# First experts prepared beside the last batch of an attention, and an attention's last projections done beside what follows

## Chip, cores and metric

The kernel runs on 1 core of one Trainium2 chip. The metric is the device time of one launch in microseconds (us). The kernel before took 3250.25 us, the median of 3 runs (3247.16 to 3252.86).

## The reference

Four layers over 16 sequences of 256 tokens with 128 channels. Layers 0 and 1 start with a wide attention (16 heads of 64); layers 1 and 2 have a narrow one (16 heads of 8); layers 0, 1 and 2 have experts.

```python
# x: (16, 256, 128); per layer: mod = silu(c) @ wmod -> sa, ca, ga, sb, cb, gb
h = layernorm(x) * (1 + ca) + sa
x = x + ga * attention_0(h)      # causal, rope, rmsnorm of q and k, 16 heads of 64
h = layernorm(x) * (1 + cb) + sb
x = x + gb * moe_0(h)            # 8 experts of 256, top 2, silu(g) * v
x = x + ga * attention_1(mod(x)) # relative-position bias, 16 heads of 64
x = x + gb * block_1(mod(x))     # narrow attention, 16 heads of 8, layernorm,
                                 # 8 experts of 256 (relu, top 2), layernorm
x = x + ga * attention_2(mod(x)) # causal, rope, 16 heads of 8
x = x + gb * moe_2(mod(x))       # 16 experts of 64 + shared, top 2 groups of 4, top 2 experts
x = x + ga * attention_3(mod(x)) # causal over 16 x 8
x = x + gb * mix_3(mod(x))       # r * (relu(k)^2 @ Wv), with the token before mixed in
```

## The kernel before

Each part of a layer is a stage, a function for every engine, and the stages stand one behind the other in the program of each engine. An attention goes through 16 batches of 256 tokens, the wide one by 8 pairs of heads for each, one pair a tick (128 ticks), the narrow ones in 128 ticks too; the experts go by chunks of 512 tokens, one expert a tick. Within a stage the ticks are pipelined: while one pair is scored, the one before is turned and the one before that multiplied by V, and layer norm and projections of the next batch are made in pieces beside it. Between most stages stands a fence: every engine drains and waits for the other three. Behind a fence the pieces of the first batch or chunk run as a prologue, one after the other. Ahead of two attentions (layer 1's wide one, layer 2's narrow one) there is no fence, and the experts before them host their prologue in their last ticks.

Of the kernel before, what the change touches and what calls it, by code (L numbers as in the profile page):

```python
# [8 lines left out]
F16 = mybir.dt.float16  # L9
# [48 lines left out]
class Prologue:  # L58
# [9 lines left out]
    ht_free: Callable = None  # L68

# [5 lines left out]
def program(nc, dr, out, stages=STAGES):  # L75
    ctx = ExitStack()
    with ctx:
        sem = lambda n: ctx.enter_context(nc.semaphore(n))
        NB = 48900
# [4 lines left out]
        top = [0]  # L84

# [44 lines left out]
        ld_bias = sem("ld_bias")  # L130
# [145 lines left out]
        def start_up():  # L276
            def sync(e):
# [11 lines left out]
                e.dma_start(mask16, dr["mask16"]).then_inc(ld_masks, 16)  # L289
                e.dma_start(TRI, dr["tri"]).then_inc(ld_tri, 16)  # L290
# [101 lines left out]
        def wide_attention(layer):  # L392
# [48 lines left out]
            last = 128 + 8  # L441
# [22 lines left out]
            def take_tick(t, a, b, u, ring=ring):  # L464

                for step, c in posts(t):
                    if step == "turn":
                        take(step, c)
                if 0 <= a < 16:
                    take("project", a, u, ring=ring)  # L470
                if causal and 0 <= b < 16:
                    take("turn", b, u, ring=ring)
                if 0 <= b < 16 and u in v_at:
                    take("v", b, v_at.index(u), ring=ring)
                for step, c in posts(t):
                    if step in ("c0", "c1"):
                        take(step, c)
                if norm_at(a, u):
                    take("ln", (a + 1) // 2, ring=ring)
# [166 lines left out]
            def tensor(e):  # L646
# [10 lines left out]
                for t in range(last):  # L657
# [9 lines left out]
                    if 0 <= t - 2 < 128:  # L667
                        value(e, t - 2)

# [121 lines left out]
            def vector(e):  # L791
# [16 lines left out]
                for t in range(last):  # L808
# [14 lines left out]
                    vector_squares(e, a, u)  # L823

# [33 lines left out]
            def scalar_extra(e, a, b, u):  # L858
                if 0 <= b < 16 and u in v_at[1::2]:
                    scalar_v(e, b, v_at.index(u))  # L860
                if norm_at(a, u):
# [4 lines left out]
                    elif c == 0 and hosted:  # L866
                        prologue.ht_free(e)
# [25 lines left out]
            def scalar(e):  # L893
# [7 lines left out]
                for t in range(last):  # L901
# [10 lines left out]
                    if 0 <= t - 2 < 128 and t % 2 == 1:  # L912
# [5 lines left out]
                        act(e, OT[c % 6], banks[4].rearrange("p (j t) -> p j t", j=2), ACT.Copy).then_inc(chunk_out, 1)  # L918

# [47 lines left out]
            def gpsimd(e):  # L967
                if causal:
                    begun(lambda *at: gpsimd_tick(e, *at))
                for t in range(last):  # L970
                    gpsimd_tick(e, t, t // 8 + ahead, t // 8 + 1, t % 8)

            def sync(e):
# [5 lines left out]
                for b in range(16):  # L979
# [11 lines left out]
                    if causal and b == 14:  # L991
                        s = slots["turn", 15, 7]
                        e.wait_ge(s.full, s.n)
                        e.dma_start(WF[:, 0:dr["wf0"].shape[1]], dr["wf0"]).then_inc(ld_wf, 16)

            prologue = Prologue(8, lambda i: hosted_step(i, lambda *at: take_tick(*at, ring=BK[6:8])),
                                tensor_hosted,
                                lambda e, i: hosted_step(i, lambda *at: vector_prepare(e, *at)),
                                lambda e, i: hosted_step(i, lambda *at: scalar_prepare(e, *at)),
                                lambda e, i: hosted_step(i, lambda *at: gpsimd_tick(e, *at)), nothing)  # L1000
            yield prologue
# [4 lines left out]
            for t in range(last):  # L1006
                take_tick(t, t // 8 + ahead, t // 8 + 1, t % 8)
            yield Stage(tensor, vector, scalar, gpsimd, sync)
# [32 lines left out]
        def moe(k, E, X1=None):  # L1041
# [3 lines left out]

            pairs = k == 2
            top[0] = base + (12288, narrow_written, 0)[k]
            own, own_g = Own(sem(f"moe_v{k}")), Own(sem(f"moe_g{k}"))
            SG = [alloc(512) for _ in range(0 if k == 1 else 3)]
            H = [alloc(512) for _ in range(4 if pairs else 6)]  # L1050
            nr = 3 if pairs else 2
            HTS = HT + [alloc(512) for _ in range(nr - 2)]
            ACC = [alloc(512).rearrange("p (i c) -> p i c", i=4) for _ in range(2)]
            CMB = [alloc(64) for _ in range(nr)]
            CTT = [alloc(512) for _ in range(nr)]
            w1, w2 = alloc(1024), alloc(1024)
            gl, gp, gk, sm = alloc(64), alloc(64), alloc(64), alloc(96)
# [6 lines left out]
            else:  # L1064
# [3 lines left out]
                CB = [alloc(4096).rearrange("p (u t) -> p u t", u=8) for _ in range(nr)]  # L1068
            sc, gr, gt = alloc(16), alloc(256), alloc(256)
# [31 lines left out]
            prologue = [(c, p) for c in range(ahead) for p in pieces + (["spread"] if pairs else [])]  # L1101
# [37 lines left out]
            def tensor_piece(e, c, p):  # L1139
# [3 lines left out]
                elif p == "x1":  # L1143
                    u = slots["x1", c]
                    bk = fill(e, u)
                    for i in range(4):
# [36 lines left out]
            def tensor_down(e, t):  # L1183
                c, u = t // nunit, t % nunit
                if pairs:
                    bk = banks[4 + c % 2]
                    if u == 0:
                        v = slots["spread", c]
                        e.wait_ge(v.free, v.n)
                        if c >= 2:  # L1190
                            e.wait_ge(gated, d0 + 4 * c - 4)
                        for i in range(4):
# [16 lines left out]

            def tensor(e):  # L1210
# [183 lines left out]

            def vector(e):
                e.wait_ge(ld_wf, 16 * (k + 1))
                e.wait_ge(ld_tri, 16)
                if pairs:
                    for i in range(nr):
                        e.memset(CTT[i][0:32, :], 1.0).then_inc(own.sem, own.up())  # L1400
                    e.wait_ge(own.sem, own.n)
                e.wait_ge(ld_gf, 16 * (k + 1))
                for c, p in prologue:
                    vector_piece(e, c, p)
                for t in range(T + 2):
# [7 lines left out]
                    if t == modulated_at:  # L1413
                        modulation.vector(e, slots["gates",], slots["shifts",])
                    if guest and 0 <= t - guests_at < guest.steps:
# [3 lines left out]
            def scalar_piece(e, c, p):  # L1419
                s = c % nr  # L1420
                if p in ("turn", "x1"):
                    if c >= nr:
                        v = slots["g" if k == 1 else "v", nunit * (c - nr) + nunit - 1, nf - 1]
                        e.wait_ge(v.full, v.n)
                    if p == "turn":
# [23 lines left out]

            def scalar(e):  # L1450
                e.wait_ge(ld_wf, 16 * (k + 1))
                for c, p in prologue:
                    scalar_piece(e, c, p)
                for t in range(T):
# [3 lines left out]
                    if t == modulated_at - 1:  # L1458
                        modulation.scalar(e)
                    if guest and 0 <= t - guests_at < guest.steps:  # L1460
# [20 lines left out]

            def gpsimd(e):
                if X1 is None:
                    for c, p in prologue:
                        if p == "stats":
                            norm.rstd(e, c)
                for t in range(T + 2):
                    if t >= 2 and (t - 2) % nunit == nunit - 1:
                        gpsimd_finish(e, (t - 2) // nunit)
                    if t < T:  # L1490
                        for c, p in steps(t):
                            if p == "stats":
                                norm.rstd(e, c)
                    if guest and 0 <= t - guests_at < guest.steps:
# [19 lines left out]
            def sync(e):  # L1514
                for c in range(8):
# [7 lines left out]
            guest = yield None  # L1523
            for c, p in prologue:
                take_piece(c, p)
            for t in range(T + 2):
# [11 lines left out]
                if t == modulated_at:  # L1538
                    take("m", "gates")
                    take("m", "shifts")  # L1540
                if guest and 0 <= t - guests_at < guest.steps:
                    guest.take(t - guests_at)
            if guest:
# [4 lines left out]
                guest.ht_free = ht_free  # L1548
            yield Stage(tensor, vector, scalar, gpsimd, sync)
# [11 lines left out]
        top[0] = base  # L1561
        X1A = alloc(4096)
        QKB = [alloc(512) for _ in range(2)]
        REST = alloc(512)
        PARTS = [alloc(768).bitcast(BF16).rearrange("p (a t) -> p a t", a=3) for _ in range(2)]
        stacks = lambda: alloc(1024).bitcast(BF16).rearrange("p (j t) -> p j t", j=8)
        QST, KST = [stacks() for _ in range(2)], [stacks() for _ in range(2)]
        VR = [alloc(288 + 24) for _ in range(4)]
        VB = [v[:, 0:288].rearrange("p (t h d) -> p t h d", t=2, h=16) for v in VR]
        HT3 = alloc(512)  # L1570
        narrow_written = top[0] - base
# [9 lines left out]
        stack_top = top[0]  # L1581
# [104 lines left out]
        def narrow_attention(k):  # L1686
# [7 lines left out]
            top[0] = stack_top  # L1694
# [5 lines left out]
            if k == 1:  # L1700
# [4 lines left out]
                bqs = alloc(1)  # L1705
# [30 lines left out]
            last = 128 + 24  # L1736

            def steps(t):
# [12 lines left out]
            of_chunk = ["stats0", "stats1", "normed0", "normed1", "turn"]  # L1751
# [5 lines left out]
            def hosted_step(i):  # L1757

                return [[(0, "stats0"), (0, "stats1")], [(0, "normed0"), (0, "normed1")], [(0, "turn")],
# [113 lines left out]
            def tensor_hosted(e, i):  # L1873
                if i == 3:
# [3 lines left out]

            def tensor(e):
                if not hosted:  # L1880
                    e.wait_ge(ld_wi, 16)
                    for b, piece in prologue:
                        tensor_piece(e, b, piece)
                for bank, n in settled:
                    e.wait_ge(bank.free, n)
                for t in range(last):
# [15 lines left out]
                    for b, piece in steps(t):  # L1902
                        tensor_piece(e, b, piece)

# [120 lines left out]
            def vector_hosted(e, i):  # L2025
                if i == 0:
                    e.wait_ge(ld_wa, 64)
                    e.tensor_copy(W, w16).then_inc(widened, 1)
                    ones_vector(e)
                for b, piece in hosted_step(i):  # L2030
                    vector_piece(e, b, piece)

            def vector(e):
                if not hosted:
                    e.wait_ge(ld_wi, 16)
                    e.tensor_scalar(bqs, bq, 8.0 ** -0.5, None, ALU.mult).then_inc(bias_scaled, 1)
                    ones_vector(e)
                pads_vector(e, False)
                if not hosted:
                    for b, piece in prologue:  # L2040
                        vector_piece(e, b, piece)
                for t in range(last):
                    if t < 128:
                        rowmax(e, t)
                    if t:
                        for step, b in posts(t - 1):
                            vector_post(e, step, b)
                        for b, piece in steps(t - 1):
                            vector_piece(e, b, piece)

            def scalar_piece(e, b, p):
                if p == "turn":
# [4 lines left out]
                    elif c == 0 and hosted:  # L2057
                        hosting.ht_free(e)
# [8 lines left out]
            def scalar_hosted(e, i):  # L2067
                for b, piece in hosted_step(i):
                    scalar_piece(e, b, piece)

            def scalar(e):
                if hosted:
                    e.wait_ge(gated, 32 * k)
                else:
# [780 lines left out]
```

## Time and profile before

| | |
|---|---|
| median of 3 runs | 3250.25 us |
| the profiled execution | 3244.65 us, its span 3242.9 us |
| mean granted TensorE clock | 0.952 |
| TensorE matmul busy | 2817.1 us (87%) |
| VectorE busy | 2159.6 us (67%) |
| ScalarE busy | 1693.9 us (52%) |
| GpSimd busy | 1044.4 us (32%) |
| chain that ended last | PE 53%, DVE 18%, POOL 13%, issue 10% |

PE is TensorE's matmuls, PEld its weight loads, DVE VectorE, ACT ScalarE and POOL GpSimd; times in a trace are counted from the start of the span. The wide attention of layer 0 ends at about 700 us, that of layer 1 at about 1710 us, layer 1's narrow attention at about 2030 us and layer 2's at about 2640 us. "Idle before" and the waits name what ended an engine's idle time; "issue" in the chain is time for which the profile shows no wait. The granted clock is a share of 2.4 GHz: 0.50 is 1.2 GHz.

### The profile page before, as it was taken

The numbers are of one execution on the slowest core, as the hardware profiler recorded it, in microseconds if no ns is written. First come the engines' busy times: TensorE is split into PE (matmuls) and PEld (weight loads), VectorE is DVE, ScalarE is ACT, GpSimd is POOL, SyncE is SP. The second block draws the span as 40 slices with busy tenths as digits, with TensorE's granted clock in tenths as the row PEclk, the third lists the DMA queues.
The fourth block names the chain that finished last, engine by engine and source line by source line (L and its number), as shares of the span: only waits on it lengthen the run. The fifth ranks groups of instructions, "written<-read, shape, count | busy, mean of one in ns | idle before, by whom it ended". The sixth has DMA issues, their size and how long they took to land.

```text
span 3242.9 us, 68936 instructions
## 1 busy us (share of the span) xinstructions
PE 2817.1 (87%) x25404; PEld 1887.0 (58%) x25404; DVE 2159.6 (67%) x5846; ACT 1693.9 (52%) x4067; POOL 1044.4 (32%) x1444
## 2 busy tenths in 40 slices
PE   5999999959999999999984998899699957995885
PEld 2666666646666666666762554566566634553663
DVE  5888888736666566666653886444577748874657
ACT  2887877833333577776761666233245532322553
POOL 5778888610000011111113453112323301003322
PEclk8999999979999999999996999899899979997998
DMA  2111111140000011111114442000244413424640
GB/s 96 28 28 28 28 28 28 28 145 1 14 1 1 19 28 33 35 28 28 28 28 133 132 131 73 1 14 1 64 139 117 127 42 64 86 53 133 170 133 27
DMA packets 189693, 188.14 MB, mean 58 GB/s; under 512 B 14272, under 2 KB 165888, under 8 KB 188592
## 3 DMA queue, kind: packets, MB, share of 16 engines
q1 hardware_dynamic: 189360, 183.73, 21.6%
q8 instruction: 205, 3.36, 0.4%
q14 instruction: 128, 1.05, 0.1%
HBM read 130.36 MB, written 53.31 MB: 57 GB/s over the span
## 4 chain that ended last, share of the span: by engine, by line
PE 53%; DVE 18%; POOL 13%; issue 10%; ACT 2%; DMA 2%; SPq 1%; POOLq 0%; DVEq 0%; ACTq 0%
PE pb L168 48%; POOL big L960 3%; POOL big L934 3%; DVE big L1944 2%; PE pb L612 2%; POOL big L925 1%; POOL big L926 1%; DVE big L234 1%; SPq L1630 1%; POOL big L946 1%; DVE big L184 1%; ACT big L165 1%; DVE big L2384 1%; POOL big L194 1%; DVE big L775 1%
## 5 line engine op out<-in xcount | busy, mean ns | idle before, releaser
L168 PE MATMUL pb<-big 128*128 128x128 f32 (+13 forms) x20220 | 2532.9, 332 | 217.5 <-DVE big L1944 53.2
L168 PEld LDWEIGHTS pb<-big 128*128 128x128 f32 (+5 forms) x20220 | 1576.3, 146 | 970.1 <-issue 528.7
L165 ACT ACTIVATE big<-pb 128x512 f32<-128x512 f32 (+7 forms) x1444 | 827.1, 618 | 582.9 <-PE pb L168 316.9
L165 ACT ACTIVATE big<-pb,big 128x512 f32<-128x512 f32 (+2 forms) x504 | 308.2, 631 | 793.9 <-PE pb L168 576.5
L1944 DVE TENSOR_REDUCE big<-pb 128x4 f32<-128x1024 f32 (+1 forms) x256 | 278.2, 1087 | 117.5 <-PE pb L168 114.7
L179 POOL TENSOR_TENSOR big<-big 128x128 f32<-128x128 f32 x224 | 99.6, 460 | 673.2 <-DVE big L176 672.9
L883 ACT ACTIVATE big<-big 128x256 f32<-128x256 f32 x512 | 253.9, 497 | 71.9 <-DVE big L780 69.9
L883 ACT ACTIVATE big<-pb,big 128x128 f32<-128x128 f32 (+1 forms) x512 | 255.2, 512 | 63.4 <-DVE big L760 63.2
L960 POOL TENSOR_TENSOR big<-big 128x512 f32<-128x512 f32 x128 | 159.2, 1271 | 341.7 <-DMA big<-recip 341.7
L775 DVE CUSTOM_DVE_ANT_0 big<-pb,big 128x256 f32<-128x256 f32 x512 | 186.6, 421 | 93.5 <-PE pb L168 93.1
L1372 DVE SCALAR_TENSOR_TENSOR big<-pb,big 128x128 f32<-128x128 f32 x512 | 144.0, 344 | 149.4 <-PE pb L168 149.4
L1350 DVE SCALAR_TENSOR_TENSOR big<-pb,big 128x512 f32<-128x512 f32 x200 | 148.6, 749 | 90.8 <-PE pb L168 63.9
L192 POOL TENSOR_SCALAR big<-big 128x4 f32<-128x4 f32 (+1 forms) x104 | 25.7, 247 | 497.4 <-DVE big L187 497.4
L612 PEld LDWEIGHTS pb<-big 64*128 64x128 f32 x3584 | 146.9, 139 | 61.1 <-ACT big L883 42.3
L934 POOL TENSOR_TENSOR big<-big 128x32 f32<-128x32 f32 x32 | 174.1, 5441 | 2.7
L612 PE MATMUL pb<-big 64*128 64x64 f32 x3584 | 155.6, 223 | 18.9 <-ACT big L883 18.9
L686 DVE TENSOR_TENSOR big<-pb,big 128x512 f32<-128x512 f32 x256 | 164.0, 681 | 11.9 <-PE pb L168 10.6
L822 DVE COPY big<-pb 128x384 f32<-128x384 f32 (+1 forms) x256 | 157.0, 613 | 3.2 <-PE pb L612 2.7
L2384 DVE TENSOR_REDUCE big<-pb 128x8 f32<-128x1024 f32 x64 | 78.3, 1224 | 83.3 <-PE pb L168 83.2
L245 PE MATMUL pb<-big 128*128 128x128 f32 x256 | 47.6, 317 | 97.6 <-DVE big L234 89.9
L176 DVE TENSOR_TENSOR big<-pb,big 128x128 f32<-128x128 f32 x128 | 34.8, 288 | 138.9 <-PE pb L168 134.4
L925 POOL TENSOR_TENSOR big<-big 128x256 f32<-128x256 f32 x128 | 82.1, 642 | 108.4 <-DVE big L686 104.9
(136 smaller groups left out, 2315.7 us busy)
## 6 DMA issues: line engine op xcount, KB each, us to landing
big<-parts SPq DMA_DIRECT2D x96, 512.0 KB, 4.1
parts<-big SPq DMA_DIRECT2D x384, 96.0 KB, 2.3
big<-recip SPq DMA_DIRECT2D x64, 512.0 KB, 6.5
big<-comb SPq DMA_DIRECT2D x32, 512.0 KB, 8.3
parts<-big SPq DMA_DIRECT2D x192, 64.0 KB, 2.1
big<-gates SPq DMA_DIRECT2D x8, 1024.0 KB, 6.1
big<-in_wa SPq DMA_DIRECT2D x2, 2048.0 KB, 12.4
big<-in_wf SPq DMA_DIRECT2D x1, 3156.0 KB, 15.0
```

Of the source, the lines that this page charges most:

```text
L165: return e.activation(o, i, f, bias=bias, scale=scale)
L168: return e.matmul(o, l, r_, start=start, stop=stop, skip_group_check=True)
L612: t = e.transpose(banks[2 * (p % 2) + half][:, 64 * at:64 * at + 64], PS[p % 2][rows, i, 128 * blk:128 * blk + 128], IDF[rows, rows])
L686: t = e.tensor_tensor(h3(D), h3(bk), TAB[:, 2 * qk + kk, tile, :].unsqueeze(1).to_broadcast([128, 8, 64]), ALU.mult)
L775: t = e.tensor_tensor_reduce(ps[:, i, x], banks[2 * (p % 2) + i][:, x], U[:, 2 * j + i, 128 - 128 * qt:384 - 128 * qt], 1.0, -3.0e38, ALU. ...
L822: e.tensor_copy(*turned_out(t - 1, 0)).then_inc(even_out, 1)
L883: t = e.activation(ps, banks[2 * s + i][:, at:at + w] if causal else ps, ACT.Exp, bias=NM[s][:, m:m + 1], scale=rstd_q(b)[:, qt, h:h + 1] ...
L934: e.tensor_tensor(half, half, HALF, ALU.pow).then_inc(rms_made, 1)
L960: e.tensor_tensor(OT[k % 6], OT[k % 6], R[:, 2 * i:2 * i + 2, :], ALU.mult).then_inc(chunk_scaled, 1)
L1350: e.scalar_tensor_tensor(out=H[n % hn], in0=bk[:, :], scalar=B2[:, nf * u + f:nf * u + f + 1], in1=sg, op0=ALU.add, op1=ALU.mult).then_inc ...
L1372: x = e.scalar_tensor_tensor(out=ACC[s][:, i, :], in0=bk[:, 128 * i:128 * i + 128], scalar=CMB[s][:, E * i + u:E * i + u + 1], in1=ACC[s][ ...
L1944: e.tensor_reduce(m[:, :, 0:n, jj], two[:, :, 0:width].rearrange("p e (q x) -> p e q x", q=n), AXX, ALU.max, negate=True).then_inc(maxed, 1)
```

## The change

Four fences go: between layer 0's wide attention and its experts, between layer 1's wide and narrow attention, between that and the experts of layer 1, and between layer 2's narrow attention and its experts. Each stage now gives two guests: a start (its prologue in steps), hosted by the last ticks of the stage before, and a tail, hosted by the first ticks of the stage behind. The wide attention's loop ends with tick 129 in place of 135, and the scaling and output projection of its last batch are the tail's four steps; the narrow one's loop ends with tick 136 in place of 151. The starts of experts run from tick 120 (layer 0, 7 steps, a step a tick), 126 (layer 1, 9 steps) and 116 (layer 2, 19 steps, two chunks), the start of the narrow attention from tick 112 (12 steps). The guests' banks come from a ring of two banks of PSUM. Tiles of the stages are laid elsewhere in SBUF, so that those of guest and host lie apart, or the guest waits for the host's (`mem_free`, `ht_free`). The router's weights of layer 0 are loaded at the start of the kernel; layer 1's weights for the wide attention are loaded behind the tail. Cut to its core:

```diff
-class Prologue:
+class Guest:
...
     ht_free: Callable = None
+    mem_free: Callable = None
...
+                e.dma_start(WF[:, 6144:6312], dr["wf0"][:, 6144:6312]).then_inc(ld_wg, 16)
...
-            last = 128 + 8
+            last = 128 + 2
+            guests_at = 120 if causal else 112
...
                     if 0 <= t - 2 < 128:
                         value(e, t - 2)
+                    if 0 <= t - guests_at < guest.steps:
+                        guest.tensor(e, t - guests_at)
...
+                    if b == 14:
+                        if causal:
+                            s = slots["turn", 15, 7]
+                            e.wait_ge(s.full, s.n)
+                            e.dma_start(WF[:, 0:6144], dr["wf0"][:, 0:6144]).then_inc(ld_wf, 16)
+                        guest.sync(e)
+
+            def tail_sync(e):
+
+                s = slots["c1", 15]
+                e.wait_ge(s.full, s.n)
+
+            start = Guest(8, lambda i: hosted_step(i, lambda *at: take_tick(*at, ring=BK[6:8])),
+                          tensor_hosted,
+                          lambda e, i: hosted_step(i, lambda *at: vector_prepare(e, *at)),
+                          lambda e, i: hosted_step(i, lambda *at: scalar_prepare(e, *at)),
+                          lambda e, i: hosted_step(i, lambda *at: gpsimd_tick(e, *at)), nothing)
+            tail = Guest(4, lambda i: take_tick(131 + i, 16, 17, 3 + i, ring=BK[6:8]),
+                         lambda e, i: tensor_extra(e, 131 + i, 16, 17, 3 + i),
+                         lambda e, i: vector_extra(e, 131 + i, 16, 17, 3 + i),
+                         lambda e, i: None,
+                         lambda e, i: gpsimd_tick(e, 131 + i, 16, 17, 3 + i), tail_sync)
+            _, guest = yield start, tail
+
+            def ht_free(e):
+                s = slots["v", 13, 3]
+                e.wait_ge(s.full, s.n)
+            guest.ht_free = ht_free
+            guest.mem_free = lambda e: e.wait_ge(pair_valued, p0 + 120)
             if causal:
                 begun(take_tick)
             flips = [BK[1 + i % 3].use() for i in range(0 if causal else 12)]
             settled = [(b, b.n) for b in BK[0:5]]
...
-            prologue = [(c, p) for c in range(ahead) for p in pieces + (["spread"] if pairs else [])]
+
+            def hosted_step(i):
+
+                if k == 0:
+                    return [(0, pieces[i])]
+                if k == 1:
+                    return [(0, p) for p, step in zip(pieces, (0, 2, 3, 6, 8)) if step == i]
+                first = dict(zip(pieces + ["spread"], (0, 1, 2, 4, 6, 7, 8, 9, 10)))
+                second = dict(zip(pieces + ["spread"], (3, 7, 8, 10, 12, 14, 15, 16, 18)))
+                return [(c, p) for c, found in ((0, first), (1, second)) for p in pieces + ["spread"] if found[p] == i]
...
+            def weights_in(e):
+
+                if k == 0:
+                    e.wait_ge(ld_wg, 16)
+                else:
+                    e.wait_ge(ld_wf, 16 * (k + 1))
+
+            def tensor_hosted(e, i):
+                if i == 0:
+                    weights_in(e)
+                for c, p in hosted_step(i):
+                    tensor_piece(e, c, p)
+
+            def tail_at(t):
+
+                return t if k == 0 else t - 1
+
             def tensor(e):
                 e.wait_ge(ld_wf, 16 * (k + 1))
-                for c, p in prologue:
-                    tensor_piece(e, c, p)
                 for t in range(T + 2):
                     if t < T:
                         tensor_up(e, t)
@@ -1221,6 +1307,8 @@
                             tensor_piece(e, c, p)
                     if t == modulated_at:
                         modulation.tensor(e, slots["gates",], slots["shifts",])
+                    if 0 <= tail_at(t) < tail.steps:
+                        tail.tensor(e, tail_at(t))
                     if guest and 0 <= t - guests_at < guest.steps:
...
+            def vector_hosted(e, i):
+                if i == 0:
+                    weights_in(e)
+                    e.wait_ge(ld_tri, 16)
+                for c, p in hosted_step(i):
+                    if c == 0 and p == "logits":
+                        start.mem_free(e)
+                        if pairs:
+                            for n in range(nr):
+                                e.memset(CTT[n][0:32, :], 1.0).then_inc(own.sem, own.up())
+                    vector_piece(e, c, p)
+
...
             def sync(e):
-                for c in range(8):
+                tail.sync(e)
+                if k == 0:
+                    next_weights(e)
+                for c in range(2, 8):
...
-                take_piece(c, p)
+            def sync_hosted(e):
+                if pairs:
+                    for c in range(2):
+                        sync_spread(e, c)
+
+            start = Guest((7, 9, 19)[k], lambda i: [take_piece(c, p) for c, p in hosted_step(i)],
+                          tensor_hosted, vector_hosted, scalar_hosted, gpsimd_hosted, sync_hosted)
+            tail, guest = yield start, None
+            settled = BK[5].n
...
-            last = 128 + 24
+            last = 128 + 9
+            guests_at = 126 if k == 1 else 116
...
-            of_batch = ["qk0", "qk1", "split", "v"] if causal else ["qk0", "split", "v"]
-            prologue = [(0, piece) for piece in of_chunk] + [(b, piece) for b in range(2) for piece in of_batch] + \
-                [(1, piece) for piece in of_chunk]
-            hosted = causal
-
             def hosted_step(i):
 
+                if k == 1:
+                    return {1: [(0, "stats0"), (0, "stats1")], 2: [(0, "normed0"), (0, "normed1")], 3: [(0, "turn")],
+                            5: [(1, "stats0"), (1, "stats1")], 6: [(1, "normed0"), (1, "normed1")], 7: [(1, "turn")],
+                            10: [(0, "qk0"), (0, "split"), (0, "v")], 11: [(1, "qk0"), (1, "split"), (1, "v")]}.get(i, [])
...
+            def tail_at(t):
+
+                return {5: 0, 6: 1, 9: 2, 11: 3}.get(t, -1) if k == 1 else -1
...
-                for b, piece in prologue:
-                    take_piece(b, piece)
-            settled = [(b, b.n) for b in BK[0:5]] if hosted else []
+                    if k == 1 and b == 5:
+                        tail.sync(e)
+                        e.dma_start(WA[:, 0:384].bitcast(F16), dr["wa2"]).then_inc(ld_wa, 16)
+                        e.dma_start(WA[:, 1152:2176], dr["rope8"]).then_inc(ld_wa, 16)
+                guest.sync(e)
+
+            def own_tail(i):
+
+                return (("back0", 15), ("back1", 15)) if i == 0 else ((("a", "c", "d")[i - 1], 15),)
+
+            def tail_do(post):
+                def go(e, i):
+                    for step, b in own_tail(i):
+                        post(e, step, b)
+                return go
+
+            start = Guest(12 if k == 1 else 7, lambda i: [take_piece(b, piece, BK[6:8]) for b, piece in hosted_step(i)],
+                          tensor_hosted, vector_hosted, scalar_hosted, gpsimd_hosted, sync_hosted)
+            own_end = Guest(4, lambda i: [take(step, b, ring=BK[6:8]) for step, b in own_tail(i) if step != "d"],
+                            tail_do(tensor_post), tail_do(vector_post), tail_do(scalar_post), tail_do(gpsimd_post), nothing)
+            tail, guest = yield start, own_end
+
+            def ht_free(e):
+                s = slots["c" if k == 1 else "v", 13]
+                e.wait_ge(s.full, s.n)
+            guest.ht_free = ht_free
+            guest.mem_free = lambda e: e.wait_ge(scored_t, p0 + 112)
+            settled = [(b, b.n) for b in BK[0:5]] if k == 2 else []
             for t in range(last):
                 for h in neg(t):
                     take("neg", h)
@@ -2195,13 +2346,17 @@
                         take(step, b)
                 for b, piece in steps(t):
                     take_piece(b, piece)
...
-        begun = [next(part) for part in parts]
+        ends = [next(part) for part in parts]
+        starts, tails = [s for s, _ in ends[1:]] + [None], [None] + [t for _, t in ends]
         wide0, moe0, wide1, narrow1, moe1, narrow2, moe2, attention3, mix = (
-            part.send(guest) for part, guest in zip(parts, begun[1:] + [None]))
-        plan = [start_up(), first, fence(), wide0, fence(), next_weights(), moe0, wide1, fence(), narrow1, fence(), moe1, narrow2,
-                fence(), moe2, fence(), attention3, fence(), mix, fence(), store()]
+            part.send(beside) for part, *beside in zip(parts, tails, starts))
+        plan = [start_up(), first, fence(), wide0, moe0, wide1, narrow1, moe1, narrow2, moe2, fence(), attention3, fence(), mix,
+                fence(), store()]
         block = ctx.enter_context(nc.Block())
 
         @block.sync
```

## Rows read from the trace of the kernel before

**Rows 1.** Windows: bounds, length, then busy (instructions) by engine, granted clock, DMA share, GB/s.
```profile
680.00:730.00 50.00, 22.85 (x118) 15.65 (x119) 12.08 (x38) 9.09 (x21) 7.09 (x8) 0.69 0.44 149
740.00:770.00 30.00, 30.00 (x152) 20.00 (x151) 17.49 (x46) 10.72 (x16) 0.00 (x0) 1.00 0.00 1
1700.00:1780.00 80.00, 36.27 (x219) 20.50 (x217) 28.63 (x73) 12.19 (x19) 23.22 (x33) 0.62 0.45 129
1790.00:1820.00 30.00, 27.01 (x319) 15.33 (x319) 25.95 (x54) 20.76 (x29) 15.16 (x31) 1.00 0.50 136
2020.00:2050.00 30.00, 16.06 (x82) 9.64 (x75) 9.00 (x31) 5.39 (x9) 6.55 (x16) 0.72 0.00 0
2630.00:2690.00 60.00, 17.32 (x102) 10.80 (x99) 33.18 (x110) 7.13 (x12) 4.12 (x8) 0.57 0.18 38
2700.00:2730.00 30.00, 26.42 (x132) 17.05 (x131) 26.39 (x69) 9.74 (x14) 3.34 (x6) 1.00 0.24 50
```

**Rows 2.** Waits of TensorE at the first seam, 685 to 725 us: total, times, longest.
```profile
PE pb L168 <- POOL big L960: 13.8, 1, 13.8
```

More of the change, by code:

```diff
@@ L823, in vector @@
                     vector_squares(e, a, u)
+                    if 0 <= t - guests_at < guest.steps:
+                        guest.vector(e, t - guests_at)
             def scalar_v(e, b, n):
@@ L1067, in moe @@
                 GBI = WF[:, 3618:3634]
[L1068 to L1069 removed]
+                CB = [a.rearrange("p (u t) -> p u t", u=8) for a in CB]
             modulation = Modulation(k + 1, sc, gr, gt)
@@ L1521, in sync @@
                     guest.sync(e)
-            guest = yield None
-            for c, p in prologue:
-                take_piece(c, p)
+            def sync_hosted(e):
+                if pairs:
+                    for c in range(2):
[4 more added lines that the diff above has]
+            settled = BK[5].n
             for t in range(T + 2):
@@ L1540, in moe @@
                     take("m", "shifts")
+                if 0 <= tail_at(t) < tail.steps:
+                    tail.take(tail_at(t))
                 if guest and 0 <= t - guests_at < guest.steps:
@@ L1548, in moe @@
                 guest.ht_free = ht_free
+                guest.mem_free = nothing
             yield Stage(tensor, vector, scalar, gpsimd, sync)
@@ L1580, in program @@
         OTB = [alloc(256) for _ in range(2)]
-        stack_top = top[0]
+        stack_top = top[0] - base
+        place(16384)
+        X1A = alloc(4096)
+        place(21736)
+        QKB.append(alloc(512))
+        REST = alloc(512)
+        VR = [alloc(288 + 24) for _ in range(4)]
+        VB = [v[:, 0:288].rearrange("p (t h d) -> p t h d", t=2, h=16) for v in VR]
+        HT3 = alloc(512)
+        bqs1 = alloc(1)
         parts_sent = [sem(f"parts_sent{i}") for i in range(2)]
@@ L1873, in tensor_hosted @@
             def tensor_hosted(e, i):
-                if i == 3:
+                if k == 1 and i == 0:
+                    e.wait_ge(ld_wi, 16)
+                if k == 2 and i == 3:
                     e.wait_ge(widened, 1)
@@ L1903, in tensor @@
                         tensor_piece(e, b, piece)
+                    if tail_at(t) >= 0:
+                        tail.tensor(e, tail_at(t))
+                    if 0 <= t - guests_at < guest.steps:
+                        guest.tensor(e, t - guests_at)
             def tensor_post(e, step, b):
@@ L2026, in vector_hosted @@
                 if i == 0:
-                    e.wait_ge(ld_wa, 64)
-                    e.tensor_copy(W, w16).then_inc(widened, 1)
+                    if k == 1:
+                        e.wait_ge(ld_wi, 16)
+                        e.tensor_scalar(bqs, bq, 8.0 ** -0.5, None, ALU.mult).then_inc(bias_scaled, 1)
+                    else:
+                        e.wait_ge(ld_wa, 64)
+                        e.tensor_copy(W, w16).then_inc(widened, 1)
                     ones_vector(e)
                 for b, piece in hosted_step(i):
+                    if b == 0 and piece == "qk0":
+                        start.mem_free(e)
                     vector_piece(e, b, piece)
             def vector(e):
[L2034 to L2037, printed above, removed]
                 pads_vector(e, False)
[L2039 to L2042, printed above, removed]
+                for t in range(last + 1):
                     if t < 128:
@@ L2049, in vector @@
                             vector_piece(e, b, piece)
+                        if tail_at(t - 1) >= 0:
+                            tail.vector(e, tail_at(t - 1))
+                        if 0 <= t - 1 - guests_at < guest.steps:
+                            guest.vector(e, t - 1 - guests_at)
             def scalar_piece(e, b, p):
@@ L2056, in scalar_piece @@
                         e.wait_ge(s.full, s.n)
-                    elif c == 0 and hosted:
-                        hosting.ht_free(e)
+                    elif c == 0:
+                        start.ht_free(e)
                     norm.modulated(e, c, lambda n: HTn[c % 3][:, 256 * n:256 * n + 256])
@@ L2068, in scalar_hosted, with scalar_post @@
                 for b, piece in hosted_step(i):
+                    if b == 0 and piece == "qk0" and k == 1:
+                        start.mem_free(e)
+                        e.wait_ge(bias_scaled, 1)
                     scalar_piece(e, b, piece)
+            def scalar_post(e, step, b):
+                if step == "a":
+                    s = slots["a", b]
+                    bk = empty(e, s)
+                    if b >= 2:
+                        v = slots["c", b - 2]
+                        e.wait_ge(v.full, v.n)
+                    act(e, OTB[b % 2], bk[:, 0:256], ACT.Copy).then_inc(s.free, 1)
             def scalar(e):
-                if hosted:
+                if k == 2:
                     e.wait_ge(gated, 32 * k)
-                else:
-                    e.wait_ge(bias_scaled, 1)
-                    for b, piece in prologue:
-                        scalar_piece(e, b, piece)
                 for t in range(last):
@@ L2197, in narrow_attention @@
                     take_piece(b, piece)
+                if tail_at(t) >= 0:
+                    tail.take(tail_at(t))
+                if 0 <= t - guests_at < guest.steps:
+                    guest.take(t - guests_at)
             yield Stage(tensor, vector, scalar, gpsimd, sync)
         def layer3_attention():
-            top[0] = stack_top
+            place(20480)
             own, own_g = Own(sem("layer3_v")), Own(sem("layer3_g"))
```

206 lines of the change are left out of this document (104 added, 102 removed).

## The prediction

> Where the change acts, the kernel is bound by latency. At four seams every engine drains, and then the next stage's first pieces run as one chain. At the first seam one wait of TensorE for the last scaling pass on GpSimd takes 13.8 us [rows 2]. TensorE is busy 23 of 50, 36 of 80, 16 of 30 and 17 of 60 us there, at granted clocks of 0.69, 0.62, 0.72 and 0.57 [rows 1].
>
> The change removes four fences, moves the next stage's preparation beside the last ticks of the stage before, and moves the last batch's scaling and output projection beside the next stage's first ticks. No arithmetic goes away, so the gain is the seams' time less the time that their matmuls need at the neighbours' pace. First seam: 118 at 152 in 30 us are 23 us, 27 saved. Second: 219 at 319 in 30 us are 21, 59 saved. Third: 82 at the experts' 152 in 30 us are 16, 14 saved. Fourth: 102 at 132 in 30 us are 23, 37 saved. Together 137 us.
>
> Some is given back. The narrow attention still fills its pipeline, some 10 us of the second seam. At the fourth, VectorE did 33 us of work within the seam, and it is busy 26 of 30 us in steady experts and narrow attention alike; a part of that routing work will stretch the ticks that host it, some 12 us. Guest instructions sit in order in each queue, so that a tick waits where a guest's chain is slower than a tick: some 10 us over the four. That leaves about 105 us: 3250 - 105 = 3145 us.
>
> The strongest way to the other side: the hosted chains stall attention ticks on the in-order queues so often that the seams' time only moves, and tail traffic delays the first expert as well; then the kernel ends at some 3265 us.
>
> I predict 3145 us, between 3110 and 3190 us; the chance of faster is 0.95, of the same 0.02, of slower 0.03.

## The result, and the profile after

The kernel after takes 3155.95 us (median of 4 runs, 3155.41 to 3156.93) against 3251.32 us before (4 runs here, 3 in the table further up): a ratio of 0.9709, 95% interval 0.9692 to 0.9726, 95.4 us less. The profiled executions' spans, 3242.9 and 3155.0 us, lie 87.9 us apart; the account below is of these spans.

The page of the kernel after: part 1, two rows of part 2 (slices of 79 us), part 4's shares, and two groups of part 5.

```profile
PE 2817.9 (89%) x25404; PEld 1886.5 (60%) x25404; DVE 2159.4 (68%) x5846; ACT 1694.9 (54%) x4067; POOL 1047.2 (33%) x1444
...
PE   5999999989999999999997998989699978895885
...
PEclk8999999999999999999997999999899989996997
...
PE 55%; DVE 19%; POOL 13%; issue 7%; ACT 2%; DMA 2%; SPq 1%; DVEq 0%; POOLq 0%; ACTq 0%
...
L174 PE MATMUL pb<-big 128*128 128x128 f32 (+13 forms) x20220 | 2538.2, 333 | 186.6 <-DVE big L2069 54.1
...
L974 POOL TENSOR_TENSOR big<-big 128x512 f32<-128x512 f32 x128 | 159.7, 1275 | 273.6 <-DMA big<-recip 273.6
```

Every engine's busy time is what it was (TensorE 2817.1 and 2817.9 us, VectorE 2159.6 and 2159.4 us), with the same number of instructions. Only idle time went: "issue" in the chain fell from 10% to 7%, and TensorE's mean granted clock rose from 0.952 to 0.962.

To find where the time went, I take fixed instructions as posts: the last exponential of each wide attention, the first and last row maximum of each narrow one, the first and last expert product. The windows view of the kernel before, from the last such instruction of one stage to the first of the next, at the four seams (bounds, length, busy by engine with counts, granted clock, DMA share, GB/s):

```profile
683.00:726.10 43.10, 17.55 (x90) 13.07 (x91) 8.87 (x32) 5.46 (x12) 7.09 (x8) 0.65 0.51 173
1698.20:1749.50 51.30, 17.69 (x93) 13.10 (x93) 9.11 (x47) 5.25 (x13) 15.07 (x18) 0.65 0.45 128
2007.10:2054.00 46.90, 30.52 (x225) 17.93 (x225) 12.92 (x44) 17.37 (x25) 10.08 (x25) 0.82 0.00 1
2617.70:2689.30 71.60, 26.59 (x257) 17.12 (x254) 35.10 (x117) 14.83 (x24) 5.20 (x12) 0.64 0.14 31
```

The same seams in the kernel after:

```profile
684.10:692.10 8.00, 7.33 (x37) 3.83 (x38) 1.19 (x3) 4.37 (x9) 0.00 (x0) 0.79 0.25 61
1681.10:1686.70 5.60, 4.87 (x37) 2.31 (x37) 1.65 (x6) 2.04 (x7) 0.00 (x0) 0.70 0.01 3
1949.80:1978.30 28.50, 24.08 (x219) 13.85 (x214) 10.38 (x36) 16.75 (x24) 6.89 (x17) 1.00 0.01 2
2569.20:2596.80 27.60, 21.43 (x223) 12.18 (x220) 15.62 (x48) 12.73 (x19) 1.32 (x4) 0.80 0.53 115
```

The seams went from 43.1, 51.3, 46.9 and 71.6 us to 8.0, 5.6, 28.5 and 27.6 us: 143.2 us gone, and TensorE is busy for most of what is left, where before it was idle for more than half of the first, the second and the fourth seam. The clock granted in them rose as well (0.65 to 0.79, 0.65 to 0.70, 0.82 to 1.00, 0.64 to 0.80). The Trainium skill, "TensorE: Matmul & The Clock Gate", section "What's actually happening", has the engine at 1.2 GHz when idle and 2.4 GHz when busy; these rows agree in direction: the clock rose where TensorE's busy share rose (41% to 92%, 34% to 87%, 65% to 84% and 37% to 78%).

But the stages beside the seams grew. Lengths between the posts:

| stage | before | after | |
|---|---|---|---|
| seam 1: wide 0 to experts 0 | 43.1 | 8.0 | -35.1 |
| experts 0 (hosts a tail) | 358.9 | 362.7 | +3.8 |
| wide attention 1 (hosts a start) | 590.0 | 603.1 | +13.1 |
| seam 2: to narrow 1 | 51.3 | 5.6 | -45.7 |
| narrow 1 (hosts a tail, its last ticks a start) | 257.6 | 263.1 | +5.5 |
| seam 3: to experts 1 | 46.9 | 28.5 | -18.4 |
| experts 1 (hosts a tail) | 281.7 | 285.5 | +3.8 |
| narrow 2 (hosts a start of two chunks) | 271.4 | 294.8 | +23.4 |
| seam 4: to experts 2 | 71.6 | 27.6 | -44.0 |
| experts 2 (hosts a tail) | 232.1 | 237.8 | +5.7 |

143.2 us saved, 55.3 us given back: 87.9 us. What is not in the table is the same length in sum.

Not every host pays. Wide attention 0 hosts a start as well and keeps its length (604.7 and 603.9 us from the first to the last exponential). Its last 16 pairs, before and after:

```profile
620.70:683.00 62.30, 52.16 (x587) 37.51 (x583) 29.79 (x70) 46.72 (x159) 19.41 (x17) 0.97 0.30 88
```
```profile
622.40:684.10 61.70, 53.40 (x611) 38.64 (x607) 38.72 (x97) 47.88 (x162) 20.87 (x19) 1.00 0.31 87
```

VectorE did 8.9 us more there, norm and routing of experts 0, and the pairs took no longer. TensorE waited there for none of the guest's products; its longest wait was 3.1 us, for the scaling on GpSimd (2.6 before).

### The profile page after: what moved, and what is told of

Read it like the earlier page. It is cut to its first block, busy times and chain, and to the rows that moved or that the text cites. A ratio compares the mean times of both kernels' runs of the same rounds, so it can differ in the third digit from the quotient of the medians.

```text
span 3155.0 us, 68904 instructions
## 1 busy us (share of the span) xinstructions
PE 2817.9 (89%) x25404; PEld 1886.5 (60%) x25404; DVE 2159.4 (68%) x5846; ACT 1694.9 (54%) x4067; POOL 1047.2 (33%) x1444
## 4 chain that ended last, share of the span: by engine, by line
PE 55%; DVE 19%; POOL 13%; issue 7%; ACT 2%; DMA 2%; SPq 1%; DVEq 0%; POOLq 0%; ACTq 0%
PE pb L174 50%; POOL big L974 3%; POOL big L948 3%; DVE big L2069 2%; PE pb L620 2%; DVE big L240 1%; POOL big L939 1%; DVE big L785 1%; POOL big L940 1%; SPq L1750 1%; ACT big L895 1%; DVE big L190 1%; POOL big L960 1%; POOL big L200 1%; DVE big L2539 1%
## 5 line engine op out<-in xcount | busy, mean ns | idle before, releaser
L974 POOL TENSOR_TENSOR big<-big 128x512 f32<-128x512 f32 x128 | 159.7, 1275 | 273.6 <-DMA big<-recip 273.6
L251 PE MATMUL pb<-big 128*128 128x128 f32 x256 | 45.6, 306 | 72.7 <-DVE big L240 63.8
L553 PEld LDWEIGHTS pb<-big 128*128 128x128 f32 x512 | 64.6, 144 | 75.5 <-issue 67.0
```

What stands on the lines that cost most here:

```text
L974: e.tensor_tensor(OT[k % 6], OT[k % 6], R[:, 2 * i:2 * i + 2, :], ALU.mult).then_inc(chunk_scaled, 1)
```

## The experiments

Six kernels, each a change to the kernel after. Theory A is that the dependent chains laid beside other work are what pays, and that the hosts give time back for reasons that can be named; the rival differs from run to run. The kernel before, measured again beside them, took 3247.3 us with the first four and 3249.2 us with the last two (3251.3 above), so differences of 2 to 4 us between medians say nothing.

### The four fences put back

```diff
-        plan = [..., fence(), wide0, moe0, wide1, narrow1, moe1, narrow2, moe2, fence(), ...
+        plan = [..., fence(), wide0, fence(), moe0, wide1, fence(), narrow1, fence(), moe1, narrow2, fence(), moe2, fence(), ...
```

> The kernel after, with its four fences put back and every guest left where it is (the starts beside the stage before, the tails beside the stage behind). Theory A, that the gain comes from the chains being laid beside other work and the fences by themselves cost only a drain each: some 5 us a seam, so about 3176 us. Theory B, that the stop of all four engines was the cost and the hosting only follows from it: most of the gain goes, about 3230 us.

Measured: 3155.72 us (3155.13 to 3158.00), ratio 0.9720 (0.9702 to 0.9737) against 0.9709 (0.9692 to 0.9726) without them: the same within the intervals, and 5 us a seam are not there. The expert products of layer 0 by the instruction view of the run with fences (count, shortest/median/longest ns, first and last start), and then of the kernel after:

```profile
L1438 DVE SCALAR_TENSOR_TENSOR big<-pb,big x128: 715/751/753, 691.8 to 1054.9; 128x512 f32<-128x512 f32 x128
```
```profile
L1438 DVE SCALAR_TENSOR_TENSOR big<-pb,big x128: 718/751/753, 692.1 to 1054.8; 128x512 f32<-128x512 f32 x128
```

The first starts at 691.8 against 692.1 us. Between the posts the four seams are 7.3, 6.2, 29.3 and 29.2 us with the fences, 2.3 us more in sum than without. Once the chains are hosted, the stop of the engines costs nothing that the medians show, and the rival's 3230 us is ruled out. What the fences cost in the kernel before, with serial chains beside them, this run does not show.

### The starts by themselves, then the tails by themselves

In the first kernel the stage before hosts nothing, and all steps of a start run one after the other behind it. In the second all steps of a tail run behind its own stage. Neither has a fence at the four seams.

```diff
+            lone = n in (0, 2, 3, 5)
+            host = idle(nothing) if lone else mine
+            plan.append(part.send((tails[n], host)))
+            if lone:
...
+                for i in range(mine.steps):
+                    mine.take(i)
+                plan.append(apart(mine, mine.sync))
```

> The kernel after, with the four new starts run by themselves at the head of their own stage, no fence, the tails still beside the first ticks. Theory A, that the starts' chains are the larger half of the gain: the prologue chains of before (22, 29, some 15 and 51 us) come back, less the 13 and 23 us that layer 1's wide and layer 2's narrow attention lost while hosting: some 60 us more, about 3216 us, and both attentions' last ticks at their old pace. Theory B, that the tails are the larger half: only some 20 us more, about 3176 us.

```diff
+            plan.append(part.send((idle(before.sync) if before else None, starts[n])))
+            own = tails[n + 1]
+            if own and n in (0, 2, 3, 5):
+                for i in range(own.steps):
+                    own.take(i)
+                plan.append(apart(own, nothing))
```

> The kernel after, with the four tails run by themselves at the end of their own stage, no fence, the starts still hosted by the stage before. Theory A (the starts are the larger half): about 35 us more, 3191 us. Theory B (the tails are the larger half): some 70 us more, 3226 us. If the tails are what slows the stages that host them, those stages' lengths fall by the 4 to 6 us each that they gained.

Measured: starts by themselves 3199.18 us (ratio 0.9850, 0.9834 to 0.9865), 43 us more than the kernel after; tails by themselves 3184.08 us (0.9806, 0.9785 to 0.9827), 28 us more. Both pay, the starts more. Theory A had the order right and each too large (60 and 35 us). Together the two are 71 us of the 95; the rest comes back in neither. The hosts confirm where time was given back: with the starts apart, wide attention 1 and narrow attention 2 run at their old pace. Exponentials of wide attention 1 and row maxima of narrow attention 2, in that run (instruction view):

```profile
L895 ACT ACTIVATE big<-big x512: 492/494/511, 1097.1 to 1686.6; 128x256 f32<-128x256 f32 x171
```
```profile
L2069 DVE TENSOR_REDUCE big<-pb x128: 890/959/961, 2314.7 to 2585.9; 128x6 f32<-128x768 f32 x128
```

589.5 and 271.2 us, against 590.0 and 271.4 before and 603.1 and 294.8 after. With the tails apart, experts 0, narrow 1 and experts 2 fall back to 357.2, 257.2 and 231.8 us (before 358.9, 257.6, 232.1). Expert products of layer 0, with the tails apart:

```profile
L1438 DVE SCALAR_TENSOR_TENSOR big<-pb,big x128: 717/751/753, 712.5 to 1069.7; 128x512 f32<-128x512 f32 x128
```

Experts 1 stay at 284.7 us, so their 3.8 us are not the tail's. Narrow 1 still hosts its start there, so that start costs it nothing either. At seams 1 and 2 the two parts add up: 17.6 + 17.2 = 34.8 of 35.1 us, 26.7 + 18.5 = 45.2 of 45.7 us. At seams 3 and 4 they don't: 10.2 + 2.7 of 18.4 us, 25.7 + 5.6 of 44.0 us. The 18.2 us that are left need both parts serial, or the fence too; no run tells which.

### More room between the guest's pieces in narrow attention 2

```diff
-                first = dict(zip(pieces + ["spread"], (0, 1, 2, 4, 6, 7, 8, 9, 10)))
-                second = dict(zip(pieces + ["spread"], (3, 7, 8, 10, 12, 14, 15, 16, 18)))
+                first = dict(zip(pieces + ["spread"], (0, 3, 7, 10, 12, 13, 14, 15, 19)))
+                second = dict(zip(pieces + ["spread"], (5, 9, 12, 16, 18, 20, 21, 22, 26)))
...
-            start = Guest((7, 9, 19)[k], lambda i: [take_piece(c, p) for c, p in hosted_step(i)],
+            start = Guest((7, 9, 27)[k], lambda i: [take_piece(c, p) for c, p in hosted_step(i)],
...
-            guests_at = 126 if k == 1 else 116
+            guests_at = 126 if k == 1 else 110
```

> The kernel after, with the start of layer 2's experts in layer 2's narrow attention given more room between the pieces (from tick 110, 27 steps, the transposes of a chunk two to four ticks behind the piece that feeds them, the same work). Theory A, that the 23 us which this attention lost are TensorE standing in its own queue at guest transposes for a chain on VectorE: the waits for the norm and for the routing shrink and 6 to 12 us come back, about 3147 us. Theory B, as the prediction had it, that VectorE's added work stretches the ticks: under 2 us come back, 3154 to 3157 us.

Measured: 3141.97 us (3140.25 to 3144.73), ratio 0.9676 (0.9660 to 0.9691), 14 us less than the kernel after. TensorE's waits in the last ten pairs of narrow attention 2, kernel after, 2528 to 2570 us (line waiting, line waited for: total, times, longest):

```profile
PE pb L251 <- DVE big L240: 5.9, 2, 3.8
PE pb L1230 <- DVE big L1401: 5.2, 1, 5.2
PE pb L2040 <- DVE big L1387: 2.5, 1, 2.5
```

and with more room, 2525 to 2562 us:

```profile
PE pb L174 <- DVE big L2069: 3.5, 3, 1.6
PE pb L2040 <- DVE big L1387: 2.5, 1, 2.5
PE pb L174 <- DMA big<-parts: 2.5, 1, 2.5
PE pb L174 <- ACT big L171: 1.0, 1, 1.0
```

L251 and L1230 are guest transposes, of the normed tokens and of the routing; their 11.1 us of waiting are gone. Counted from pair 104, where the hosting has not begun in either, the last row maximum starts after 64.9 us in place of 68.6 (45.1 before), so 3.7 us came back in the attention, 7.8 at the seam (27.6 to 19.8 us) and 1.4 in the experts behind it, 12.9 us in all. So the spacing brought some 13 us, more than theory A had said, but mostly at the seam: of the 23 us within the attention nearly 20 stayed. TensorE's idle time from pair 104 on fell only from 14.6 to 11.7 us (2.4 before), as other waits took the place of those that went: for the attention's own row maxima TensorE now waits 5.6 us in place of 0.8. And TensorE was busy for 53.2 us of it, about as in the kernel after (54.0), where before it was 42.7. Stages that this kernel does not touch also differ: wide attention 1 takes 597.7 us against 603.1, the first 104 pairs of narrow attention 2 take 3.3 us more. Lengths of stages therefore carry an uncertainty of 3 to 5 us from one kernel's profile to another's, and the 14 us of the medians are not all the edit's.

### The hosted routing of the first chunk done three times

```diff
+                    if pairs and c == 0 and p in ("top_a", "top_b"):
+                        at2 = 0 if p == "top_a" else 2
+                        for _ in range(2):
+                            keep_top2(e, own, v3(gl)[:, at2:at2 + 2, :], 2, E, TRI16, v3(gk)[:, at2:at2 + 2, :], w1, w2)
                     vector_piece(e, c, p)
```

> The kernel after, with the two top-2 passes of the first chunk, hosted by layer 2's narrow attention, done three times in place of once, with the same result: 4 extra passes of about 3.4 us of VectorE, 13.6 us. Theory A, that VectorE's guest work lies in the attention's own chain (its row maxima stand behind it in the same queue): the stretch of the last ten pairs grows by the full 11 to 14 us, and the kernel takes about 3168 us. Theory B, that the 23 us were mostly TensorE's stalls at guest transposes and VectorE has the slack for more: the stretch grows by under 5 us, at most 3161 us.

Measured: 3165.03 us (3162.32 to 3167.11), ratio 0.9744 (0.9728 to 0.9760), 9 us more than the kernel after. The row maxima of narrow attention 2 in this run and in the kernel after:

```profile
L2073 DVE TENSOR_REDUCE big<-pb x128: 889/958/961, 2270.8 to 2577.4; 128x6 f32<-128x768 f32 x128
```
```profile
L2069 DVE TENSOR_REDUCE big<-pb x128: 891/959/962, 2274.4 to 2569.2; 128x6 f32<-128x768 f32 x128
```

306.6 us against 294.8, 11.8 us more; counted from pair 104, so by the hosting ticks alone, 81.5 against 68.6 us, 13.0 us more for 13.7 us of added VectorE work. (The median rose by less, 9 us; the stages ahead of the edit were some 4 us quicker in this run.) By its numbers this is theory A: guest work on VectorE at this place is paid for nearly in full. But the way in which it is paid is not the one that theory A names. TensorE's longest wait in the last ten pairs of this run:

```profile
PE pb L1230 <- DVE big L1401: 20.3, 1, 20.3
```

It was 5.2 us in the kernel after, 15.1 us less, which covers the whole growth of 13.0 us. The added passes lie in the chain that the guest's routing transpose waits for, and TensorE stands at that transpose, with what is behind it in its program. For the attention's own row maxima it waits 1.0 us from pair 104 on (0.8 in the kernel after). So the run does not show what VectorE work would cost that no guest transpose waits for.

The windows view shows what the last ten row maxima (from the start of the first to that of the last) consist of: kernel before, kernel after, and routing done three times.

```profile
2600.20:2617.70 17.50, 15.87 (x284) 11.07 (x280) 10.57 (x19) 9.32 (x14) 2.14 (x7) 1.00 0.16 54
```
```profile
2528.60:2569.20 40.60, 26.73 (x302) 17.91 (x300) 27.23 (x76) 11.51 (x19) 5.93 (x12) 0.76 0.06 20
```
```profile
2523.80:2577.40 53.60, 24.46 (x302) 16.89 (x300) 40.96 (x101) 11.51 (x19) 5.92 (x12) 0.73 0.03 10
```

From before to after, VectorE did 16.7 us more (27.23 less 10.57), and the pairs took 23.1 us more. Of these, TensorE was idle for 12.2 us (13.9 against 1.6) and busy for 10.9 us longer, with only 18 matmuls more on record, at a granted clock of 0.76 in place of 1.00. The idle time of the kernel after is three kinds of waits, 13.6 us together, each for VectorE's guest work (their lines stand under the run with more room). How much of the longer busy time is the lower clock and how much the guests' own matmuls, no run tells.

### The first splits of narrow attention 1 three ticks later

```diff
-                            10: [(0, "qk0"), (0, "split"), (0, "v")], 11: [(1, "qk0"), (1, "split"), (1, "v")]}.get(i, [])
+                            13: [(0, "qk0"), (0, "split"), (0, "v")], 14: [(1, "qk0"), (1, "split"), (1, "v")]}.get(i, [])
...
-            start = Guest(12 if k == 1 else 7, ...
+            start = Guest(15 if k == 1 else 7, ...
```

> The kernel after, with the first two projections and splits of layer 1's narrow attention moved three ticks later in layer 1's wide attention (ticks 125 and 126 in place of 122 and 123), the same work. Theory A, that the 6 us which the wide attention lost at its pairs 122 to 125 are GpSimd doing the 6 us of splits ahead of the scaling that TensorE waits for: the stretch from the first to the last exponential falls from 603 to about 597 us, the other stall at pair 116 stays, and the whole is 3150 to 3156 us, as the parts then come back later for the narrow attention. Theory B, that the ticks are stretched by the sum of guest work whatever its place: the stretch stays at 603 us and the time at 3156 us or more.

Measured: 3153.02 us (3145.49 to 3157.60), ratio 0.9706 (0.9689 to 0.9723): the same as the kernel after. GpSimd's timeline in the kernel after (start, duration, line, operation, count, idle before), then with the splits later:

```profile
1652.68 0.61 POOL L1728 CAST big<-big 128x512 bf16<-128x512 f32 x1 [20.20 <-DVE big L2085]
1653.37 1.09 POOL L1732 TENSOR_TENSOR big<-big 128x512 f32<-128x512 f32 x1
1654.53 0.61 POOL L1734 CAST big<-big 128x512 bf16<-128x512 f32 x1
1655.22 1.09 POOL L1736 TENSOR_TENSOR big<-big 128x512 bf16<-128x512 f32 x1
1656.27 2.52 POOL L974 TENSOR_TENSOR big<-big 128x512 f32<-128x512 f32 x2
...
1662.32 2.49 POOL L974 TENSOR_TENSOR big<-big 128x512 f32<-128x512 f32 x2
```
```profile
1654.51 4.97 POOL L974 TENSOR_TENSOR big<-big 128x512 f32<-128x512 f32 x4 [21.42 <-DMA big<-recip]
...
1667.99 0.61 POOL L1728 CAST big<-big 128x512 bf16<-128x512 f32 x1 [5.56 <-DVE big L2085]
```

In the kernel after, the guest's splits (L1728 to L1736) stand ahead of the host's scaling (L974), which ends at 1664.8 us, and TensorE waits for it:

```profile
PE pb L174 <- POOL big L974: 6.4, 1, 6.4
```

and with the splits later:

```profile
PE pb L174 <- POOL big L974: 1.8, 1, 1.8
```

With the splits later the scaling ends at 1659.5 us, this wait is shorter, and pair 125 starts 6.4 us earlier, counted from pair 112 (65.05 against 71.42 us). But two pairs on, TensorE waits 2.4 us for VectorE's copy of a guest projection (L2085), and by pair 127 the lead is 0.9 us (78.61 against 79.48). The wait was named rightly, and taking it away only moved it: counted from pair 112, the last exponential comes after 80.1 us in place of 81.0 (69.5 before). The stretch from first to last exponential takes 601.6 us, nearer theory B's 603 than theory A's 597; by itself that would not decide, as it took 597.7 us in the run with more room, which leaves this attention alone. Nor does the median, which lies in theory A's range and, by its spread, in both. The other stall, 5.2 us at pair 116, where TensorE waited 3.2 us for ScalarE, stayed as expected.

## Why the prediction was right

The forecast was 3145 us, between 3110 and 3190; measured were 3155.95 us. In what follows a seam is the time from the last exponential, row maximum or expert product of one stage to the first of the next; a start is the preparation of a stage's first batch or chunk, and a tail the scaling and projection of an attention's last batch.

**Main cause.** At four seams the kernel ran chains of short dependent steps with nothing beside them: an attention's last scaling and projection (with a round trip through DMA), and behind it the next stage's norm, transposes and routing. The change laid these chains beside the neighbours' work. The seams fell from 213 us in sum to 70, by 143.2 us, and the stages beside them gave back 55.3 us, which leaves the 87.9 us between the profiled executions (95.4 by the medians). With the starts of the four stages alone run by themselves again, the kernel took 3199.2 us, 43 us more; with the tails alone run by themselves, 3184.1 us, 28 us more. With the four fences alone put back it took 3155.7 us, no more than without: once the chains lie elsewhere, the stop of the engines costs nothing that can be measured. Whether the fences add to serial chains was not run, so some 24 us of the 95 are not put down to one of the two parts.

**Step 1, the seams are bound by latency and no work goes away.** Right: each engine's busy time is the same to 0.1%, GpSimd's to 0.3%.

**Step 2, what the seams give.** Forecast were 27, 59, 14 and 37 us, 137 in sum. Measured were 35.1, 45.7, 18.4 and 44.0 us, 143.2 in sum. The second was too large: the 80 us window reached 30 us past the first row maximum, into the filling of the narrow attention's pipeline, which stays as it was. The prediction took 10 us off for this filling; the seam came out 13 us under its sum. The others were too small by 4 to 8 us; the third and the fourth were read from windows of 30 and 60 us, where the seams are 46.9 and 71.6 us long.

**Step 3, what the hosts give back: mis-sized.** Forecast were 22 us beside the filling: 12 for VectorE's guest work, which would stretch the ticks of layer 2's narrow attention, and 10 for ticks that wait where a guest's chain is slower than a tick, over all four seams. Measured were 55.3 us: 23.4 in that attention, 13.1 in layer 1's wide attention, 18.8 in the four stages that host tails.

The second of the two mechanisms is the one that the traces show, and it was the one sized too small. In the last ten pairs of layer 2's narrow attention, which took 23.1 us more, TensorE stood 11.1 us at two kinds of guest transposes until VectorE had done the norm and the routing, and 2.5 us at a transpose of its own for the guest's copy of the logits. With the guest's routing of one chunk done three times, 13.7 us more work for VectorE, the ticks that host it took 13.0 us more; TensorE's one wait at the routing transpose grew from 5.2 to 20.3 us, while it waited only 1.0 us for the attention's own row maxima. So the length of a guest's chain is paid for where TensorE meets its end too early. The Trainium skill, "TensorE: Matmul & The Clock Gate", section "The mechanism", says that matmuls start and end in program order; the trace agrees, as nothing ran on TensorE in the 20.3 us ahead of that transpose.

The rest of the 23.1 us is TensorE itself: busy 10.9 us longer for 18 more matmuls on record, at a granted clock of 0.76 in place of 1.00. The forecast had no term for a host whose matmuls run slower.

The first mechanism, that VectorE's guest work stretches the ticks by itself, is shown only in part. With the guest's pieces spread over more ticks the waits at the transposes went, and some 13 us came back, 3.7 in that attention and the rest at the seam and in the experts behind it; the whole kernel took 3142.0 us. But 19.7 us of that attention's loss stayed, and TensorE then waited 5.6 us for row maxima in place of 0.8. Against it stands layer 0's wide attention, which took on 8.9 us of VectorE work in its last 16 pairs and kept its length (61.7 us, 62.3 before); there TensorE waited at no guest transpose.

In layer 1's wide attention two waits make up 11.6 of the 13.1 us: four pairs in which TensorE waited 3.2 us for ScalarE, why was not followed further, took 5.4 us more, and three in which it waited 6.4 us for GpSimd, busy with the guest's splits ahead of the host's scaling, took 6.2 us more. With these splits three ticks later the second wait fell to 1.8 us, but other waits took its place, and by the last pair 0.9 us was left of the gain.

The forecast's 10 us had to cover the tails as well. Stages that host a tail run 4 to 6 us longer each, and three of the four return to their old length when the tails run by themselves.

**How close it came is in part luck.** Gains and losses both came out larger than forecast: 143.2 us gained at the seams where 127 were expected after the filling, 55.3 us lost in the hosts where 22 were. The error in the losses was twice that in the gains, and the two cancelled in part: 95.4 us saved where 105 were forecast.

**Stays open.** At the two seams behind a narrow attention, 18.2 of 62.4 us come back neither with the starts nor with the tails alone. How the loss in layer 2's narrow attention divides between the lower clock, the guests' matmuls and VectorE's work was not parted. Why the experts of layer 1 take 3.8 us more was not found; with other edits that leave them alone they took 282.9 to 286.7 us (281.7 before), so a part may be scatter.

## What to carry to other kernels

Move the chain of short steps first: once it lay beside other work, four fences cost nothing here. Look where in the host's queues the guest's chain ends. If TensorE comes to a guest's transpose before the other engine has fed it, what is missing of the chain is paid for in full; here 13.7 us more of it cost 13.0 us. Neither the busy share nor the guest's busy time alone prices a guest: 8.9 us of VectorE work cost nothing in one attention, and 16.7 us went with 23.1 in another. So put each guest instruction a few ticks behind what feeds it, and look what it stands ahead of in its queue; a wait taken away at one tick may come back two ticks on.

## What the runs showed that I had not expected

Four fences put back cost nothing measurable (3155.72 against 3155.95 us), though the same four stood at the seams that gave up 143 us. And the same kind of guest, the norm and routing of experts, cost one attention nothing (layer 0's, one chunk) and went with 23 us more in another (layer 2's, two chunks). And TensorE's granted clock fell in the attention that hosts the routing, from 1.00 to 0.76 over its last ten pairs, where TensorE was idle for 14 of 41 us (2 of 17.5 before); so this host, made to wait, also ran its matmuls slower, at 1.2 GHz for a part of the stretch.
